# Two reorderings at the start of layer 1's attention: ScalarE's placement of query high parts behind batch 1's key high parts, and batch 1's value projection ahead of the first row maxima

**Profiler page.** One profiled execution on the slowest core, in us unless ns is written; L12 is line 12 of the kernel. 1 busy time (PEld: TensorE's weight loads), 2 busy tenths in 40 slices (PEclk: granted clock), 3 DMA queues, 4 the chain that ended last, 5 costly groups with the idle time before them and its releaser, 6 DMA issues. The chain is left out here.

```text
span 1519.2 us, 18429 instructions
## 1 busy us (share of the span) xinstructions
PE 1249.1 (82%) x6008; PEld 880.8 (58%) x6008; DVE 1007.1 (66%) x1721; ACT 622.6 (41%) x1166; POOL 732.2 (48%) x740
## 2 busy tenths in 40 slices
PE   4889999999999999999999999867979998961000
PEld 2677767767776777777777777655743333431000
DVE  6746665565655566655655655666767888748898
ACT  2334333433333433334334423244416776763213
POOL 0455765756655756757656656656410002031107
PEclk9999999999999999999999999988978998985555
DMA  4211222122113121121221221130375310000001
GB/s 159 80 49 56 56 64 90 41 78 70 56 56 88 52 70 49 56 77 42 63 77 42 63 70 42 56 98 1 77 139 87 52 57 3 2 1 0 0 0 56
DMA packets 70487, 86.45 MB, mean 57 GB/s; under 512 B 6789, under 2 KB 40741, under 8 KB 69818
## 3 DMA queue, kind: packets, MB, share of 16 engines
q1 hardware_dynamic: 68138, 81.52, 19.6%
q10 hardware_dynamic: 2256, 3.77, 0.9%
HBM read 77.49 MB, written 7.51 MB: 56 GB/s over the span
## 5 line engine op out<-in xcount | busy, mean ns | idle before, releaser
L1473 ACT ACTIVATE yTh<-yF 128x512 fp32r<-128x512 f32 x64 | 40.4, 631 | 319.1 <-DVE yF L1045 319.1
L1207 DVE TENSOR_REDUCE nm<-banks 128x2 f32<-128x1024 f32 x128 | 151.2, 1218 | 29.1 <-PE banks L752 28.9
L1692 POOL TENSOR_TENSOR sw<-sw,sinT 128x512 f32<-128x512 f32 x80 | 103.3, 1292 | 138.5 <-ACT sw L1424 138.5
L1706 POOL TENSOR_TENSOR dec<-gb,gcol 128x512 f32<-128x512 f32 x64 | 70.5, 1102 | 198.4 <-DVE Sd L1011 193.9
L1584 ACT ACTIVATE Pb<-banks 128x512 f32<-128x512 f32 x256 | 135.0, 601 | 50.7 <-PE banks L773 50.4
L983 DVE SCALAR_TENSOR_TENSOR gs<-tg,banks 128x512 f32<-128x512 f32 x64 | 44.0, 687 | 120.2 <-ACT tg L1431 120.2
L547 PE MATMUL banks<-hTh,wgh 128*128 128x512 f32 x256 | 122.7, 479 | 0.0
L599 PE MATMUL banks<-st,qt 128*128 128x128 f32 x384 | 81.7, 297 | 37.2 <-DVE Sd L1011 21.1
L627 PE MATMUL banks<-woh,yTh 128*128 128x512 f32 x256 | 104.9, 410 | 3.4 <-DVE yTl L1048 3.4
L547 PE MATMUL banks<-hTh,wqh 128*128 128x512 f32 x256 | 106.3, 415 | 0.0
L627 PE MATMUL banks<-woh,yTl 128*128 128x512 f32 x256 | 101.5, 397 | 0.0
(11 more groups left out here) (310 smaller groups left out, 3281.0 us busy)
## 6 DMA issues: line engine op xcount, KB each, us to landing
gb<-g_scr SPq DMA_DIRECT2D x64, 256.0 KB, 3.5
raw<-in_wmod SPq DMA_DIRECT2D x40, 256.0 KB, 2.7
raw<-in_wg SPq DMA_DIRECT2D x32, 256.0 KB, 2.8
raw<-in_wo SPq DMA_DIRECT2D x32, 256.0 KB, 2.8
raw<-in_wq SPq DMA_DIRECT2D x30, 256.0 KB, 2.7
qsT<-q_scr SPq DMA_DIRECT2D x22, 256.0 KB, 7.2
q_scr<-hl SPq DMA_DIRECT2D x28, 128.0 KB, 4.7
mt<-mods_scr SPq DMA_DIRECT2D x12, 256.0 KB, 4.8
```

The lines of the kernel that those rows point to most:

```text
L1207: ve.tensor_reduce(nm[:, b, i, p:32:16], pairs[z_][:, :].rearrange("p (g t) -> p g t", g=2), AX.X, ALU.max, negate=True).then_inc(*v_nm.up ...
L1692: po.tensor_tensor(s_[:, :], s_[:, :], sinT[:, :], ALU.mult).then_inc(*g_rope.up("sin", kind, t, n))
L1706: po.tensor_tensor(dec[:, :, :], gb[s % 2][:, :, :], bc(gcol[:, t % 2, heads(t), n], 2, 128), ALU.subtract).then_inc(*g_dec.up("sub", s))
```

**Timings so far.**

| what | value |
|---|---|
| time, median of 3 (range) | 1516.97 us (1516.24 to 1517.62) |
| the profiled execution's own time, its span | 1521.12 us, 1519.2 us |
| busy of the span: PE, PEld, DVE, ACT, POOL | 82%, 58%, 66%, 41%, 48% |
| mean granted TensorE clock | 0.908 |
| chain that ended last, by engine | PE 20%, DVE 14%, POOL 4%, issue 3%, ACT 2%, DMA 1% |

**Computes.**

```python
def _L1_attn_ref(x, wq, bq, wk, bk, wv, bv):
    xq = (x @ wq + bq).reshape(B, S, H, D)      # H = 32, D = 16
    xk = (x @ wk + bk).reshape(B, S, KV, D)     # KV = 8
    xv = (x @ wv + bv).reshape(B, S, KV, D)
    ...
    q = _rope(xq, cos, sin)
    k = _rope(xk, cos, sin)
    k = jnp.repeat(k, REP, axis=2)
    v = jnp.repeat(xv, REP, axis=2)
    scores = jnp.einsum('bqhd,bkhd->bhqk', q, k) / jnp.sqrt(jnp.float32(D))
    probs = jax.nn.softmax(scores.astype(jnp.float32), axis=-1)
    return jnp.einsum('bhqk,bkhd->bqhd', probs, v).reshape(B, S, E)
```

**Modification.** Two orders change. The placement of batch 0's query high parts on ACT, which ended ACT's part of `parts(0)`, stands in `parts(1)` behind the high part of batch 1's keys. And batch 1's value projection stands ahead of the first two steps of row maxima, where it stood between the second and the third; its turn (`vturn`) stays behind the fourth. The amount of work stays as it was on every engine.

```diff
 def parts(E, b, line):
 ...
         E.proj(b, g0)
         E.high(b, k), E.low(b, k), E.stow(b, k)
+        if b:
+            E.place_high(0, g1)
         if b == 0:
             E.place_k(b)
 ...
         E.comb(b, g1)
         if b:
-            line.step(), line.step()
             E.vproj(b)
-            line.step(), line.step()
+            for _ in range(4):
+                line.step()
             E.vturn(b)
             for _ in range(10):
                 line.step()
         else:
             E.vproj(b)
             E.high(b, g1), E.low(b, g1), E.stow_high(b, g1), E.stow(b, g1)
-            E.place_q(b, g0, 0, (2,)), E.place_high(b, g1)
+            E.place_q(b, g0, 0, (2,))
             E.place_q(b, g1, 0, (2,)), E.place_q(b, g0, 1), E.place_q(b, g1, 1)
```

**Forecast.** The prediction took two successive waits ahead of the second pass, PE's for queries and DVE's for PE, as the bound, in one chain with nothing behind to absorb gains. 4.4 + 0.8 = 5.2 us gave 1511.7 us, range 1507.5 to 1514.6.

**Outcome.** New time over old: 0.9971, so close to no change.

| | before | after |
|---|---|---|
| time, median (range) | 1516.0 us (1512.73 to 1517.85, 16 runs) | 1511.21 us (1507.48 to 1515.62, 16 runs) |
| ratio after to before, 95% interval | | 0.9971, 0.9960 to 0.9982 |
| profiled execution: own time, span | 1521.12, 1519.2 us | 1508.06, 1506.3 us |
| PE, DVE, ACT, POOL busy | 1249.1, 1007.1, 622.6, 732.2 us | 1240.5, 1007.1, 622.7, 732.3 us |
| mean granted TensorE clock | 0.908 | 0.915 |

The kernel became 4.8 us faster by the medians, 1.8 to 4.0 parts in a thousand. The two profiled spans are 12.9 us apart, which is far more: the profiled execution of before, 1521.12 us, is slower than all 16 runs of the table, and that of after, 1508.06 us, stands near the fast end of its own. So the difference of the spans must be taken apart first.

A forecast was written before the change was run, and what follows sets the result against it.

The forecast's parts named there:

- The two waits: Ahead of the second pass: PE idles 5.71 us for the placed queries, then DVE idles 4.38 us until PE comes back.
- the values fit into PE's idle time: Before the row maxima: PE does batch 1's twelve value matmuls, 5.24 us in the old place, inside its 5.71 us idle.
- The term of 4.4 us: Between second and third maximum: DVE's idle 4.38 us go once the value matmuls stand in front.
- the placement on ScalarE would be issued when it was: ACT's placement behind batch 1's key high part: issue time unchanged, since its writes still land at about 1105.7.
- this placement fixes when the queries are there: Start of the maxima: the placement is issued when it was, so the queries' landing at 1116.0 stays.
- The term of 0.8 us: First maximum on DVE: starts about 0.8 us behind the landing at 1116.0, near 1116.9 and not 1117.71.
- the up to 4 us of the forecast: Before the first maximum: DVE's key low part and the products after it move forward by up to 4 us.
- The way to the other side: Second pass: value burst, then idling, keeps the clock low 35 us longer, costing 9.6 us, ending at 1521 us.

**Why the prediction was right.**

The main cause of the measured gain, 4.8 us, is that batch 1's twelve value matmuls left the middle of the first row maxima, where DVE stood idle for 4.38 us, and went into a time in which PE waits for the queries anyway. With this move alone the kernel took 1511.54 us against 1516.6, 5.1 us less, and 1513.19 against 1515.63, 2.4 us less, when run again; both 95% intervals of the ratio stay below 1.

- The forecast was 1511.7 us, a gain of 5.2 us out of two terms: 4.4 us for DVE's idle time between the second and the third maximum, and 0.8 us for an earlier first maximum. Measured were 1511.21 us and 4.8 us, and 4.5 us when run again. The two waits, PE's for a DMA and then DVE's for PE, were read rightly. The sum came out, but the second of its terms did not: in the stretch up to the second pass, counted from batch 0's first value matmul (the landmark of all such times here), the two measured 3.88 and 1.87 us in one profiled execution, and 3.87 us and nothing in the other. That the total of the first run is so near the forecast is partly luck.
- That the values fit into PE's idle time: they took 2.76 us of it and PE still waited 2.24 us. With eleven of the twelve left out PE waited 4.98 us and the second pass began no sooner, 41.50 us behind the landmark against 41.02. With all of them done twice it was 41.28. Their price in the new place is nil.
- The term of 4.4 us was 0.5 us too large. The idle 4.38 us go, but the turn of the values on PE now holds DVE for 0.49 us. With the values alone moved the stretch to the second pass shrank from 46.77 to 42.88 us, 3.9 us. The 0.49 us are the price of the low clock at that point: in the five executions in which the turn ran at 1.2 GHz, in 1.11 us, they are there, and in the one profiled execution of the kernel with the value matmuls done twice, in the same order but with the clock still full, the turn took 0.74 us and DVE did not wait.
- That the placement on ScalarE would be issued when it was, though it now stands behind batch 1's key high part: it went out 15.4 to 16.0 us behind the same landmark in every kernel, 15.44 before. ScalarE waits there for its own writes, and must: the Trainium skill, page "DMA: Bandwidth & Descriptors", section "Two DMAs through the same engine are not ordered", says that a DMA that reads what an earlier one wrote is to be issued only once the earlier one's completion semaphore has come. The trace agrees with such a wait, 5.57 us on ScalarE, and the change uses that wait by putting work ahead of it.
- That this placement fixes when the queries are there was misread, at no cost to the sum. PE's first matmul of the maxima, at 1116.02 us before the change, followed another DMA, SyncE's placement of the same queries' low parts, issued at 1108.1 and landed at 1115.9; ScalarE's high parts had landed at 1113.5. So it was over eight executions, with 1.9 to 2.8 us between the two. By these times ScalarE's placement had that much to spare. Neither a later one nor a sooner placement of the low parts was tried.
- The term of 0.8 us for DVE's earlier start is not a fixed one. DVE's products moved forward by more than the up to 4 us of the forecast: the last one began 26.8 us behind the landmark before the change and 21.5 us after it. But of these 5.3 us only those count up to the landing of the queries, and the forecast took that landing to be fixed: the first matmul at 1116.0 us, 25.75 behind the landmark. Over eight executions it lay between 24.52 and 26.68. With the placement moved the first maximum follows that landing, and without it DVE's own products hold it at 27.4 to 27.5. Moving only the placement took 1.9 us off the kernel and 2.7 us off the stretch. On top of the moved values it took 1.9 us off the stretch in one profiled execution and nothing in another. Whether this half makes the kernel faster at all, given the values, stays open: 1511.09 us with it against 1513.19 without, side by side, with overlapping intervals.
- The way to the other side, a low clock far into the second pass, did not come about, but its size was right to worry about. The clock rose 9.4 to 19.2 us behind the start of the second pass, and with it the time from there to the first output turn ranged from 23.1 to 26.4 us, up to 3.3 us. In the four executions of the changed kernel and of the one with the values alone moved it rose at 9.4 to 11.0 us, in the one profiled execution of before at 17.3. The Trainium skill, page "TensorE: Matmul & The Clock Gate", section "What's actually happening", says that the number of slow matmuls in a kernel's warm-up varies from run to run for the same kernel. These profiles agree only loosely: the wide values came from other kernels, and the latest rise of all from filling PE's gap with useless matmuls, in one execution.
- How much of the gain is the clock's stays open, but the runs allow an estimate. In the first set of runs the mean granted clock was 0.9105 before (32 runs) and 0.9120 with the values alone moved (10 runs); in the repeated set it was 0.9110 before, 0.9113 with the change and 0.9112 with the values alone. A mean that is higher by 0.001 is 3 us less of low clock, worth 0.8 us at the two rates of the second pass before (4.5 matmuls per us at a clock of 0.54, 6.2 at full clock). By this estimate the clock gave 1.2 us of the 5.1, and 0.2 us in each of the repeated two, and most of the gain is the shorter stretch.

The profiles alone would have told too good a story. Of the 12.9 us between the two profiled spans, 4.5 lie ahead of everything the change touches and 2.8 come with the clock; the stretch of the edit is worth 5.75 of them, and 3.8 us with the second profiled execution of the changed kernel in place of the first. Why the part ahead of the change differs, from 1083.9 to 1090.3 us over eight executions, was not looked into.

**What to carry to other kernels.**

When two waits stand one behind the other on different engines (here PE for a DMA, and then DVE for PE), look for work that PE does inside the second and can do inside the first: it is paid once instead of twice. An engine that must wait for its own writes before issuing a DMA should be given its ready work first; look at when the DMA was issued to see that it isn't late. Where an engine waits for several DMAs, read the landing of each: the one whose wait was seen on ScalarE was not the one that came last. And align two traces at a landmark ahead of the edit before subtracting them, since spans of single executions differ by more than a small change is worth.

**What the runs showed of the hardware.**

- The granted clock fell to 0.50 during the row maxima even where PE had been busy until 0.38 us before them; in that stretch PE's matmuls wait for DVE's reductions. In the kernel with only the placement moved it rose again to 0.99 near the end of the burst of twelve value matmuls and fell once more 7 us later, among the maxima. Its granted clock by stretch:

```profile
1114.40:1119.40 5.00, 5.00 (x13) 3.58 (x14) 2.36 (x2) 0.00 (x0) 0.00 (x0) 0.50 0.91 134
1119.40:1126.40 7.00, 4.23 (x20) 1.99 (x19) 5.60 (x5) 1.28 (x2) 0.00 (x0) 0.99 0.89 257
1126.40:1133.40 7.00, 5.41 (x16) 2.43 (x18) 6.93 (x9) 0.59 (x1) 0.00 (x0) 0.50 0.03 10
```

  The maxima themselves are no slower for it: the DVE reductions take 1.15 us each at either clock (eight in 9.14 us in the kernel with 24 value matmuls, twice four in 4.62 us in the changed one). The turn of the values in their midst is: 1.11 us at the low clock against 0.74, and 0.49 us of it fall on DVE.
- SyncE's placement of the low parts was issued 17.3 to 18.4 us behind the landmark over the eight executions, took 6.7 to 8.4 us from issue to landing, and so landed up to 2.2 us earlier or later from one to the next, with the DMA engines near 100% busy in this stretch.
- A kernel's spread goes with its granted clock. Of the 32 runs of the kernel before, the five with a mean clock of 0.908 have a median of 1520.37 us, and the three with 0.913 or 0.914 took 1511.52 to 1513.51 us.
